# Order of ScalarE's work in the encoders, and when the bias rows of keys and queries are asked for

## What was changed

Three things. ScalarE's root of the variance, once for each encoder, comes behind the high part and the encoded rows of its step instead of ahead of them. The encoded rows are taken ahead of the high part in all steps; before, this was so only in the second stream and in the last block of the first. The bias rows are three instead of four (that of k_r, which no bank copy read, is dropped), each is asked for once its own block of `z` has been read, and each has a semaphore of its own. `turn_h_i` 0 to 3 stand 4, 8, 12 and 14 units into W2r.

```diff
+BIAS_ROWS = ("q_r", "k_i", "q_i")
...
 def bias_rows(m, name):
-    k = ("k_r", "q_r", "k_i", "q_i").index(name)
+    k = BIAS_ROWS.index(name)
     return m.z[:, k * D:(k + 1) * D]
...
     def write_bias(name, n):
-        act.wait_ge(s.rows_loaded, 16 * N)
+        act.wait_ge(s.rows_loaded[BIAS_ROWS.index(name)], 16)
         act.wait_ge(*emptied(s, BANK_BEFORE[name, n]))
...
-        if u in (w1_i, w2_r):
-            deviation(STREAMS.index(UNITS[u - 1][0][-1]))
         if u in gelu_at:
             gelu(*gelu_at[u])
             hidden_hi(*gelu_at[u])
         if u in s_hi_at:
             encoded_hi(*s_hi_at[u])
-        rows_first = u in rows_at and (u >= w2_i or rows_at[u][1] == N - 1)
-        if rows_first:
+        if u in rows_at:
             encoded_rows(*rows_at[u])
         if u + AHEAD <= U_OF["v_i",] and UNITS[u][0] not in ("k_r", "k_i"):
             split_hi(u + AHEAD)
-        if u in rows_at and not rows_first:
-            encoded_rows(*rows_at[u])
+        if u in (w1_i, w2_r):
+            deviation(STREAMS.index(UNITS[u - 1][0][-1]))
...
-    pool.wait_ge(s.tensor_done, AT["turn_h_i", G - 1])
-    for name in ("k_r", "q_r", "k_i", "q_i"):
+    for k, name in enumerate(BIAS_ROWS):
+        pool.wait_ge(s.tensor_done, AT["turn_h_i", k])
         pool.dma_start(bias_rows(m, name),
-                       io.bias_rows[BIASES.index((name,)), :][None, :].to_broadcast([P, D])).then_inc(s.rows_loaded, 16)
+                       io.bias_rows[BIASES.index((name,)), :][None, :].to_broadcast([P, D])).then_inc(s.rows_loaded[k], 16)
```

More of the change, by code:

```diff
@@ L1634, in name_semaphores @@
     s.out_turned = one("out_turned")
-    s.rows_loaded = one("rows_loaded")
+    s.rows_loaded = [one("rows_loaded_" + name) for name in BIAS_ROWS]
     s.s_hi = one("s_hi")
```

## What the kernel has to compute

```python
def enc(W1, b1, g, be, W2, b2):                        # for the streams r and i
    h = gelu(_ln(x @ W1.T + b1, g, be))                # 2048 -> 2048, layer norm over the row
    return (h @ W2.T + b2).reshape(Bsz, N, D)          # N = 4 blocks of D = 512
sr, si = enc(er_...), enc(ei_...)
qr, qi = heads(sr @ Wq_r.T + bq_r), heads(si @ Wq_i.T + bq_i)
kr, ki = heads(sr @ Wk_r.T + bk_r), heads(si @ Wk_i.T + bk_i)
vr, vi = heads(sr @ Wv_r.T + bv_r), heads(si @ Wv_i.T + bv_i)
...   # complex scores, softmax, two outputs, interference, measurement, post layer, top network
```

## Baseline

| | before |
|---|---|
| time, median of 3 (lowest to highest) | 422.24 us (422.19 to 422.92) |
| profiled execution: its time / span of its slowest core | 424.89 us / 422.9 us |
| spans of the 8 cores | 420.0 to 422.9 us |
| PE busy | 388.6 us (92%) |
| DVE busy | 323.3 us (76%) |
| ACT busy | 242.8 us (57%) |
| DMA, mean over the span | 109.30 MB, 258 GB/s |
| chain that ended last | PE 41%, DMA 23%, DVE 23%, ACT 7% |
| DMA z<-in_bias_rows in that chain | 4% |

### One profiled run, no edit

The page is one execution under the profiler, slowest core; times in us unless marked ns, Lnnn a source line. Parts: engine busy times, 40 slices in busy tenths (PEclk is TensorE's granted clock), DMA queues, the critical chain, the costliest instruction groups (busy, mean ns, idle before and its releaser), DMA issues.

```text
span 422.9 us, 4315 instructions; the slowest of 8 cores (420.0 to 422.9 us)
## 1 busy us (share of the span) xinstructions
PE 388.6 (92%) x1626; PEld 290.5 (69%) x1626; DVE 323.3 (76%) x269; ACT 242.8 (57%) x318; POOL 24.6 (6%) x37
## 2 busy tenths in 40 slices
PE   0899999789998999999999999998999899989986
PEld 0567666568876877778778888885764476766746
DVE  1688777889888888928999878989998958199330
ACT  1656556598877998856668873252424376520342
POOL 4500000000000001000000002201010000000000
PEclk9999999999998999999999999999999999999999
DMA  7999999999999999993999966999956992895000
GB/s 187 334 337 334 333 340 336 318 341 324 329 330 342 334 332 338 275 326 104 321 317 319 325 201 145 185 330 277 327 129 178 294 339 96 243 298 118 0 1 2
DMA packets 17206, 109.30 MB, mean 258 GB/s; under 512 B 2361, under 2 KB 2510, under 8 KB 4514
## 3 DMA queue, kind: packets, MB, share of 16 engines
q1 hardware_dynamic: 13922, 94.90, 68.1%
q0 software_dynamic: 2976, 13.99, 14.0%
q10 hardware_dynamic: 288, 0.13, 0.2%
HBM read 106.92 MB, written 0.00 MB: 253 GB/s over the span
## 4 chain that ended last, share of the span: by engine, by line
PE 41%; DMA 23%; DVE 23%; ACT 7%; issue 4%; SPq 1%; POOL 0%; DVEq 0%; ACTq 0%
PE banks L554 26%; DMA raw<-in_units 15%; PE banks L566 7%; DMA z<-in_bias_rows 4%; DMA late<-in_units 4%; ACT hi L867 4%; PE banks L667 3%; DVE lo L1165 3%; DVE prod L1241 3%; DVE late L1331 3%; DVE real L1237 3%; PE banks L582 2%; DVE late L1333 1%; PE banks L813 1%; DVE full L1237 1%
## 5 line engine op out<-in xcount | busy, mean ns | idle before, releaser
L1165 DVE TENSOR_TENSOR lo<-raw,hi 128x2048 fp32r<-128x2048 f32 x62 | 141.1, 2288 | 36.5 <-ACT hi L867 36.5
L867 ACT CAST hi<-raw 128x2048 fp32r<-128x2048 f32 x62 | 117.5, 1912 | 41.4 <-DMA raw<-in_units 40.2
L554 PE MATMUL banks<-hi,x 128*128 128x512 f32 x256 | 66.8, 404 | 16.4 <-ACT hi L867 16.4
L554 PEld LDWEIGHTS banks<-hi,x 128*128 128x128 f32 x256 | 48.0, 192 | 29.4 <-issue 19.5
L554 PE MATMUL banks<-hi,h 128*128 128x512 f32 x256 | 65.5, 399 | 2.2 <-ACT hi L867 2.0
L554 PEld LDWEIGHTS banks<-hi,h 128*128 128x128 f32 x256 | 47.6, 190 | 12.5 <-issue 3.0
L554 PE MATMUL banks<-hi,s_t 128*128 128x512 f32 x192 | 50.3, 398 | 1.4 <-issue 0.8
L554 PEld LDWEIGHTS banks<-hi,s_t 128*128 128x128 f32 x192 | 35.8, 188 | 10.6 <-issue 1.1
L554 PE MATMUL banks<-lo,x 128*128 128x512 f32 x128 | 37.3, 414 | 1.7 <-DVE lo L1165 0.9
L1241 DVE TENSOR_TENSOR prod<-qk 128x2048 f32<-128x2048 f32 x12 | 27.5, 2289 | 9.3 <-ACT qk L922 8.7
L554 PEld LDWEIGHTS banks<-lo,x 128*128 128x128 f32 x128 | 23.1, 192 | 12.9 <-DVE lo L1165 8.7
(11 more groups left out here) (170 smaller groups left out, 430.2 us busy)
## 6 DMA issues: line engine op xcount, KB each, us to landing
raw<-in_units SPq DMA_DIRECT2D x75, 1024.0 KB, 13.5
sums<-in_units POOLq DMA_DIRECT2D x10, 1024.0 KB, 11.9
late<-in_units SPq DMA_DIRECT2D x8, 1024.0 KB, 16.9
home<-in_units SPq DMA_DIRECT2D x5, 1024.0 KB, 16.7
z<-in_x SPq DMA_DIRECT2D x4, 256.0 KB, 11.2
z<-in_bias_rows POOLq DMA_DIRECT2D x4, 256.0 KB, 12.9
raw<-in_x SPq DMA_DIRECT2D x1, 1024.0 KB, 6.7
qk<-qk POOLq DMA_DIRECT2D x1, 1024.0 KB, 10.4
```

Source lines behind the costliest of these rows:

```text
L554: product = nc.tensor.matmul(out, stationary[:, of, c * P:(c + 1) * P], w[part][:, c, :], start=start and here == (passes[0], 0), stop=sto ...
L867: nc.scalar.copy(split_of(m, u)[0], raw_of(m, u)).then_inc(s.hi_done, 1)
L1165: return nc.vector.tensor_tensor(out, whole, hi.bitcast(F32), ALU.subtract)
```

## Measured

The kernel now needs 1.2% more time.

The kernel got slower: 428.05 us (427.95 to 429.11) against 422.22 us (422.19 to 422.92). Each is a median of 4 runs. The ratio is 1.0118, with a 95% interval of 1.0096 to 1.0141, or +5.0 us (4.1 to 6.0); the medians themselves lie 5.8 us apart.

What follows compares the result with a forecast made beforehand. DMA was taken to bound the kernel up to the key weights, TensorE from 212 us on. Bias waits won 1.5 us, less 0.5 us charged, root nothing: -1.0 us, so 421.2 us, range 419.8 to 422.6.

Steps and rivals of the forecast that it cites:

- Bias rows in time: 1.5 us won: Before the first query product and at the first late low part, TensorE's waits of 0.75 and 0.78 us would go.
- Three rows are 2.35 us of DMA; I charge 0.5 us: Three rows (0.79 MB) ahead of the last encoder units take 2.35 us; partly buffered or offset, so 0.5 us lost.
- the sum: Over the whole kernel, the gains and charges were counted as -1.0 us, giving 421.2 us.
- Root behind the high part: TensorE's 2.0 us go, the stage takes it back: In the encoders, nearly all of TensorE's 2.0 us wait goes, twice, but the DMA stage takes it back; counted as nothing.
- Encoded rows first: at most 0.65 us: TensorE's wait at 163.60 us should go, worth at most 0.65 us, only if the unit behind it has landed.
- The whole 2.35 us on the keys: 423.1 us: Rival: all 2.35 us delay the key weights; against 1.5 us won, 0.85 us slower; slower by over 0.2%: chance 0.08.

Runs made afterwards that it cites:

- the first four experiments: Kernel before with early bias rows alone (426.44 us), root moved alone (423.48), encoded rows first alone (423.20); changed kernel with bias rows asked for late (421.30).

## Afterwards

### Why the prediction was wrong

**The main cause.** The change asks for the three bias rows (of both queries and of the second stream's keys) some 13 to 36 us earlier (at 132.3, 144.2 and 156.7 us, and no longer from 167.7 us on), in a stretch in which the DMA engines are 100% busy and the encoders live on what they deliver. There the three rows push back the last encoder units and the keys' unit. TensorE runs dry, for 2.6 us ahead of the keys instead of 0.6, its granted clock falls (0.66 from 170 to 180 us instead of 1.00), and from there into the second encoder's last layer TensorE is busy without a gap, so the delay reaches the end. With the whole change in place but the three rows asked for late again, the kernel took 421.30 us, 0.9948 of before on its chip; with the early rows as the only change it took 426.44 us, 1.0060 of before on the same chip. Those two kernels are 5.1 us apart. They differ in ScalarE's order too, but its two parts, made alone, took only 0.1% and 0.2% off the time.

**"Bias rows in time: 1.5 us won."** Half right. TensorE's waits of 0.75 and 0.78 us, before the first query product and at the first late low part, did vanish. But they vanish as well when the rows of the whole change are asked for late: without the unused fourth row, with a semaphore for each row and with ScalarE's new order. Which of these does it was not tried. The earlier request bought nothing that is seen.

**"Three rows are 2.35 us of DMA; I charge 0.5 us."** The step of the prediction was that the three rows, asked for early in a full DMA queue, cost their bytes' 2.35 us of DMA and that units already in their slots hide most of it. This is the step that failed, twice. First the size: 0.79 MB at the units' 334 GB/s is 2.35 us, yet the DMA view of the changed kernel gives the rows 8.6 to 11.1% of the 50 us from 125 us on its eight cores, 4.3 to 5.5 us. All partitions (and all cores) read one 2 KB row. With 128 copies of it, on another chip, the share fell from 8.5 to 4.4% on core 0, which is the 2.2 us of the bytes, and the kernel went from 436.14 and 437.58 us (two runs) to 434.95. Second the charge: the units in the slots hid little of it. The median start of the keys went from 171.8 to 173.8 us, and with the early rows as the only change the kernel lost 2.5 us net of the waits that it removed.

**The clock, which the sum left out.** TensorE's stand of 2.6 us ahead of the keys was followed by a stretch at 1.2 instead of 2.4 GHz: from the start of the keys to the start of their third block it took 9.35 us on the slowest core and 6.61 on that of before, 2.7 us more. The median core took 25.5 us from the keys to W2i, and 23.9 where the rows were asked for late and the clock stayed at 1.00: 1.5 us. With the early rows alone the fall came between 148 and 156 us instead, behind a wait of 1.8 to 2.7 us for the encoded rows. Taking the rows first removed that wait and the stand came back at the keys: the order moves the hole but does not fill it.

**"Root behind the high part: TensorE's 2.0 us go, the stage takes it back."** The step moved ScalarE's root of the variance behind its work on the next unit. The net was right, 0.9993 of before with this part alone. The detail was not: the high part was earlier, but VectorE then waits 1.2 us for the root, and TensorE stands 2.5 us for the low part instead of 2.0 for the high one.

**"Encoded rows first: at most 0.65 us."** Taking the encoded blocks out of their banks ahead of the next unit was to save one wait of TensorE. Right as far as the interval tells: with this part alone 0.9979 (0.9960 to 0.9997) of before, some 0.9 us (0.1 to 1.7).

**"The whole 2.35 us on the keys: 423.1 us."** This rival, that all of the rows' DMA time delays the keys, had the mechanism; any slowing of over 0.2% was given 8 chances in 100. It missed the excess that goes with the single source and the fall of the clock.

**What stays open.** The full change was never timed beside the single parts on one chip. So it is not shown whether its 1.0118 against the 1.0060 of the early rows alone is due to the chip or to the early rows and ScalarE's order together. Its loss differed by chip: 1.0118 of before where the clock was 0.98 to 0.99, about 1.006 (two runs) at 0.93, 1.0021 at 0.90. Of the 5.8 us between the medians the pair of traces shows 3.1: on the slowest cores 1.3 up to the first turn of the superposed states (388.8 to 390.0 us; 1.6 by the medians of the cores), the rest in the tail (below).

Why the single source is slow is open too: whether one core's 128 reads do it or eight cores on one row was not tried, and the middle of the three early rows took 0.8 us of the 16 engines where the first and the third took 2.4 each (core 1). Asked for late, the same three rows from the same source took 4.9 to 6.8% of the 50 us from 150 us on, 2.5 to 3.4 us in all. So the single source is not the whole of it.

### What to carry to other kernels

Before moving a transfer earlier, look at the DMA share where it would land: at 1.00, what is added displaces the units that the matmuls wait for (in 50 us 15.03 MB of units beside the three rows, 17.13 beside rows of 8 partitions), and the better place for a small, unurgent load was here behind the last urgent one. Cost a broadcast from one row by the share of its queue in the trace, not by its bytes; here it was about double when asked for early, and up to 1.4 times when asked for late. And when a wait on one semaphore counts several transfers, first try to drop what nobody reads and to wait for the one that is needed.

### What the runs showed of the hardware

- Three loads of one 2 KB row each, spread over 128 partitions, on 8 cores at once, moved at some 140 to 185 GB/s (0.79 MB in 4.3 to 5.8 us of the 16 engines), against some 290 to 360 GB/s from 128 copies, and the whole core's rate fell at its lowest to 95 to 184 GB/s in a slice of 1.25 us. The units' 334 to 344 GB/s lie a little under the limit of about 358 GB/s for one core's share of memory that the Trainium skill gives (DMA: Bandwidth & Descriptors, in Bandwidth).
- TensorE's stand ahead of the keys and the clock behind it: 2.62 to 3.25 us in the changed kernel, and the clock fell on all eight cores; 0.59 to 0.65 us before, 0.77 to 1.64 us with the rows asked for late, 0.74 to 2.19 us with the encoded rows first alone, and it fell on none. A stand of 1.9 to 2.0 us at 128 us in the kernel before was followed by a fall on five cores and not on the other three.
- Chips differ in the clock: 0.98 to 1.00 by core in the result's runs and on the chip of the first four experiments, 0.90 and 0.93 over the span on the two others, with stretches at 0.81, where TensorE was busy 17.00 of 17 us. The Trainium skill (TensorE: Matmul & The Clock Gate, Part 1) tells of a limit at 13/16 of the clock once three cores of a die run dense matmuls; 0.81 agrees with it. In the runs at the fuller clock the same eight cores run the same matmuls at 0.98 to 1.00 over the span, so there the measurement differs from the page, and it decides.
- The last part of the kernel, from the first turn of the superposed states to TensorE's end, takes some 32.3 or some 33.9 us on a core, in before as in after, and the difference is the clock in its last 12 us. Two cores of after, of the same execution:

```profile
412.00:420.00 8.00, 6.15 (x39) 5.97 (x40) 1.50 (x4) 2.81 (x6) 0.00 (x0) 0.79 0.01 2
```

```profile
411.00:419.00 8.00, 6.12 (x46) 5.07 (x45) 2.56 (x8) 3.00 (x7) 0.00 (x0) 1.00 0.01 2
```

The first line is the slowest core (clock 0.79), the second core 4 (1.00). The slowest core of before's execution had no such fall (32.3 us) and that of after's had it (34.1 us): 1.8 us of the 3.1 between their spans are this. Four cores of before have the fall and three of after, so it is not put down to the change.
